# Holding the query product in PSUM while its three bf16 parts are taken

## The chip, the cores and the metric

One core of one Trainium2 chip runs the whole kernel. The metric is the device time of one execution in microseconds (us). TensorE (PE) does the matmuls, VectorE (DVE) and ScalarE (ACT) the element-wise work, GpSimd (POOL) the gathers and scatters by index, SyncE (SP) issues most of the other DMAs.

## What is computed

Two layers follow each other on x, 8 batches of 256 tokens of 128 features. Each is a cross-attention (16 heads of 8 features, 64 keys a batch) and a mixture of experts in which each token goes to its two best experts. Cut to what matters here:

```python
def _L0_xattn_ref(x, y, Wq, Wk, Wv, Wp, bp):
    q = _split_heads(x @ Wq)            # no bias, and x @ Wp + bp at the end
    ...
def _L1_xattn_ref(query, key, value, pad_mask, subsq_mask, Wq, bq, Wk, bk, Wv, bv):
    q = (query @ Wq.T + bq).reshape(n, s, H, d).transpose(0, 2, 1, 3)
    ...
    att = jnp.einsum('bhsd,bhtd->bhst', q, k) / jnp.sqrt(jnp.float32(d))
    att = jnp.where(pad_mask == 0, jnp.float32(-1000000000.0), att)
    att = jnp.where(subsq_mask == 0, jnp.float32(-1000000000.0), att)
    ...
x = x + _L0_xattn_ref(_layernorm(x), ctx_1024, ...)
x = x + _L0_ffn_ref(_layernorm(x), ...)      # 16 experts, hidden 256, top 2
x = x + _L1_xattn_ref(_layernorm(x), ctx_1024, ctx_1024, mask_B, mask_1, ...)
x = x + _L1_ffn_ref(_layernorm(x), ...)      # 8 experts, hidden 512, top 2, capacity
```

In layer 1 a query whose every key is masked weighs all keys alike. The kernel calls it dead and sets its q to 0, bias included.

## The kernel before

The scores are taken in float32 quality from bf16 matmuls: q and k are each split into three bf16 parts (high, middle, low), which DMAs lay out as 96 rows (`qst`, `kst`). For q the split is a chain: `q_product` makes a batch's q in the PSUM bank PJ (128 features x 256 queries); `q_high` (ACT) copies it to bf16 `qh`; `rest_query` (DVE) takes `qr` = q - qh; `q_middle` (ACT) copies `qr` to bf16 `qm`; `low_query` (DVE) writes `ql` = qr - qm. In layer 1 DVE first writes `qf` = (q + bq) * live (`bias_query`), and the split starts from `qf`. SP then issues the DMAs from qh, qm and ql into `qst`, in its program's order.

Batches are numbered n = 8 L + b over both layers. The kernel is a hand-written program for each engine. Attention runs in iterations i of one batch each. In iteration i PE and ACT go through a list `order(L)` of (function, offset): the softmax numerators of batch i (`scores_T` 0 to 3 on PE, their exponentials `weights` 0 to 3 on ACT), the maxima of batch i+1 (`scores` 0 to 3 on PE, `maximum` 0 to 3 on DVE, into two banks in turn, so that `scores` u waits for `maximum` u-2), the query of batch i+2, and the output, projection (`project`, layer 0, into PJ as well), residual, router and ranks of batches i-1 and i-2. DVE has its own list, `iteration` or `second_iteration`. Before PE overwrites a bank it waits for the reader that `read[bank]` names. `ln` (ACT) to `rs` (DVE, `newton`) is the inverse standard deviation of a normalisation, `shift` is -mean * rs, and `normal` (ACT) writes xn = x * rs + shift.

Between the two attentions lies the block stage, layer 0's experts: 62 blocks of 128 rows in slots s = 0 to 63. In a slot PE does `turn(s)` (a transpose of the block's rows), `hidden(s-1)` and `result(s-2)`; ACT copies the transposed rows (`xbT`) and applies bias and activation (`oT`), DVE rounds weights and adds the output bias. Pieces of layer 1's start stand at fixed slots behind `if s == ...`: the q products of n = 8 and 9 on PE at s = 50 and 56, their parts on ACT and DVE at s = 51 to 61. Behind the attention of layer 1 come PE warm-up matmuls and layer 1's experts, which the change doesn't touch.

## Time and profile before

| | |
|---|---|
| time, median of 3 runs | 345.64 us (345.32 to 347.68) |
| profiled execution | 348.94 us, of which the span of instructions is 347.1 us |
| busy, of the span | PE 270.0 us (78%), DVE 232.5 (67%), ACT 181.6 (52%), POOL 144.7 (42%) |
| mean granted TensorE clock | 0.923 |
| stages, us from the span's start | prologue 0 to 27, attention of layer 0 to 105, block stage to 196, attention of layer 1 to 284, experts of layer 1 to 347 |

The shares are averages over stages with different limits, so a stage is read by itself. The three executions differ among themselves by 0.7%.

### The profile page before, as it was taken

To read this page: it belongs to the slowest core of one execution; us is meant where nothing else is said; L and a number is where in the kernel's file an instruction comes from. 1 tells how busy PE (TensorE), PEld (TensorE's weight loads), DVE (VectorE), ACT (ScalarE), POOL (GpSimd) and SP (SyncE) were. 2 spreads that over 40 slices of the span, in tenths; PEclk is the share of its full clock that TensorE was granted. 3 is DMA by queue.
4 is the path that set the end of the run, shared out by engine and by line. 5 is a ranking of instruction groups with operands and counts; after the bars stand their busy time and mean duration, and the time that the engine had idled before them with its cause. 6 is when DMAs were issued, how large, how long until landed. Compare 5 with 4: busy or idle time off the path is not lost.

```text
span 347.1 us, 7726 instructions
## 1 busy us (share of the span) xinstructions
PE 270.0 (78%) x2153; PEld 202.3 (58%) x2169; DVE 232.5 (67%) x945; ACT 181.6 (52%) x515; POOL 144.7 (42%) x176
## 2 busy tenths in 40 slices
PE   7488839888877979888999866788888649899600
PEld 2245526565555879677989634556655323799600
DVE  7867748888875767658867718999887840253324
ACT  2456725766555746556778525677664430565200
...
GB/s 190 98 64 56 179 212 177 178 223 217 210 323 134 70 94 92 153 116 122 165 164 124 93 83 146 193 80 129 136 137 217 42 52 66 107 30 39 40 131 248
DMA packets 66906, 46.24 MB, mean 133 GB/s; under 512 B 8624, under 2 KB 62256, under 8 KB 66864
## 3 DMA queue, kind: packets, MB, share of 16 engines
...
q10 hardware_dynamic: 1136, 0.66, 1.0%
...
## 4 chain that ended last, share of the span: by engine, by line
PE 44%; DVE 24%; DMA 8%; SPq 8%; issue 7%; ACT 6%; DVEq 1%; POOL 1%; POOLq 0%; ACTq 0%
PE ps L826 8%; PE ps L817 7%; DVE mx L1022 5%; SPq L433 4%; PE ps L894 4%; PE ps L903 4%; PE ps L532 3%; DMA qst<-ql 2%; DMA w<-ys 2%; PE ps L725 2%; PE ps L807 2%; DVE xl L1231 2%; PE ps L628 2%; PE ps L666 2%; PE ps L681 1%
## 5 line engine op out<-in xcount | busy, mean ns | idle before, releaser
L1022 DVE TENSOR_REDUCE mx<-ps 128x8 bf16<-128x512 f32 x64 | 43.0, 683 | 13.3 <-PE ps L628 13.0
L1891 POOL DMA_INDIRECT xs<-xl,slot x32 | 31.5, 984 | 46.7 <-DVE slot L1193 38.7
L1927 POOL DMA_INDIRECT hT<-ys,yrow x32 | 33.4, 1044 | 33.5 <-issue 26.2
L1819 ACT ACTIVATE oT<-ps,b 128x128 f32<-128x128 f32 x124 | 38.8, 364 | 16.0 <-PE ps L817 14.6
L1728 ACT ACTIVATE pT<-ps 128x512 f32<-128x512 f32 x64 | 37.6, 593 | 16.9 <-PE ps L667 16.1
L826 PE MATMUL ps<-w,oT 128*128 x248 | 41.5, 291 | 0.9 <-ACT oT L1819 0.3
L817 PE MATMUL ps<-xbT,w1b 128*128 128x128 f32 x248 | 38.8, 279 | 1.2 <-DVE yb L1523 0.9
L1916 POOL DMA_INDIRECT xs<-xl,slot x32 | 31.7, 992 | 13.4 <-issue 7.9
L826 PEld LDWEIGHTS ps<-w,oT 128*128 128x128 f32 x248 | 32.8, 192 | 5.7 <-issue 4.8
L817 PEld LDWEIGHTS ps<-xbT,w1b 128*128 128x128 f32 x248 | 33.2, 195 | 2.5 <-ACT xbT L1663 1.8
L628 PE MATMUL ps<-kst,qst 128*128 128x128 bf16 x256 | 25.3, 231 | 9.3 <-DMA qst<-ql 6.2
L667 PE MATMUL ps<-qst,kst 128*128 128x256 bf16 x128 | 32.5, 280 | 0.0
L1663 ACT ACTIVATE xbT<-ps 128x128 f32<-128x128 f32 (+1 forms) x70 | 20.1, 288 | 23.6 <-PE ps L807 11.6
L1523 DVE TENSOR_TENSOR yb<-ps,b 128x128 f32<-128x128 f32 x62 | 17.9, 289 | 19.3 <-PE ps L826 18.9
L628 PEld LDWEIGHTS ps<-kst,qst 128*128 128x128 bf16 x256 | 19.9, 104 | 15.0 <-issue 7.9
...
L1515 DVE COPY w1b<-w 128x256 f32 x62 | 18.6, 302 | 5.8 <-issue 3.3
L1872 ACT ACTIVATE hT<-ps,b 128x256 f32<-128x256 f32 x32 | 14.2, 474 | 11.7 <-PE ps L894 11.7
L532 PE MATMUL ps<-onesb 128*128 128x512 bf16 x54 | 18.8, 526 | 1.1 <-DVE onesb L930 1.1
L1982 POOL TENSOR_TENSOR x<-x,bp 128x256 f32<-128x256 f32 x8 | 6.4, 800 | 31.2 <-DMA xs<-hT 30.6
L681 PE MATMUL ps<-pT,vb 128*32 128x256 f32 x256 | 17.2, 384 | 1.5 <-ACT pT L1728 1.4
L807 PE MATMUL ps<-ident,xb 128*128 128x128 f32 x62 | 17.3, 281 | 1.1 <-DMA xb<-xs 1.1
...
## 6 DMA issues: line engine op xcount, KB each, us to landing
...
```

The costliest lines, as they stand in the source:

```text
L532: mm(bank[:, :], m.onesb[:], m.onesb[:].unsqueeze(1).broadcast_to([P, 4, P]))
L628: i = mm(o[:, c * P:(c + 1) * P], m.qst[:, n % 3, 4 * g + c, t * P:(t + 1) * P], m.kst[:, b, 4 * g + c, :, :], start=(L == 0), stop=True, ...
L667: i = mm(o, m.kst[:, b, 2 * u + c, :, :], m.qst[:, n % 3, 2 * u + c, :], start=False, stop=True, skip_group_check=True)
L807: pe.transpose(PA[J % 2][:, 0:P], m.xb[:, J % U, 0:D], m.ident[:]).then_inc(sem.bx_ps, 1)
L817: i = mm(to_bank(J)[:, g * P:(g + 1) * P], m.w1b[:, J % 4, g * P:(g + 1) * P], m.xbT[:, J % 2, 0:P])
L826: i = mm(to_bank(J)[:, F0:F0 + D], m.h0[:, J % 2, g * P:(g + 1) * P], m.w2_0[:, g, bass.ds(e * D, D)], start=(g == 0), stop=(g == 1))
L1022: dve.tensor_reduce(m.mx[:, n % 2, u // 2, 8 * (u % 2):8 * (u % 2) + 8], PA[u % 2][:].rearrange("p (h k) -> p h k", h=8), AX.X, ALU.max).t ...
L1728: fn(m.pT[:, 2 * u:2 * u + 2, :].rearrange("p c q -> p (c q)"), PT_[u % 2][:], ACT.Exp, scale=SCALE).then_inc(sem.pT_ok, 1)
L1819: i = fn(m.h0[:, J % 2, g * P:(g + 1) * P], [PT_[0], PT_[1], PO][J % 3][:, g * P:(g + 1) * P], ACT.Relu, bias=m.b1_0[:, bass.ds(e, 1), g])
L1891: pool.indirect_dma_start(xs0[b // SPLIT], bass.IndirectOffsetOnAxis(ap=m.slot[:, 2 * b + t, k:k + 1], axis=0), m.xl[:, b % XLB, 0, t, 0:D ...
L1916: pool.indirect_dma_start(xs1, bass.IndirectOffsetOnAxis(ap=m.slot[:, 2 * b + t, k:k + 1], axis=0), xl[:, k, t, :], None, bounds_check=E1N ...
L1927: pool.indirect_dma_start(m.yl[:, b % 4, k, t, :], None, ys0[b // SPLIT], bass.IndirectOffsetOnAxis(ap=m.yrow[:, 2 * b + t, k:k + 1], axis=0),
```

## The change

For the batches n = 2 to 15 the q product stays in PJ until it is split. A new `rest` on PE multiplies the negated bf16 identity `m.less` by `qh` and accumulates into PJ, which leaves q - qh there; ACT copies `qm` out of PJ; a second `rest` subtracts `qm`, and a new ACT copy, `q_low`, writes `ql`. DVE's `rest_query` and `low_query` remain for n = 0 and 1 alone. The reader that PE waits for before it overwrites PJ is now `ql_ok`. In layer 1 the bias is added in PSUM by three one-row matmuls (its bf16 parts `bqs`, times the row `live`), and `bias_query` goes. So that a dead query's product is 0, the normalisation of layer 1 uses `rl` = rs * `lc`, where `lc` is `live` turned into columns by 16 small matmuls (s = 34) and one DVE instruction (s = 38). `live_scale` computes `rl` ahead of each `shifts`, one more small DVE instruction for each batch of layer 1.

```diff
             def q_product(L, b):
...
                 after_read("PJ")
-                read["PJ"] = (sem.qf_ok, b + 1) if L else (sem.qr_ok, n + 1)
-                mm(PJ[:, 0:S], wq[L][:], m.xnT[:, n % 2, :]).then_inc(sem.q_ps, 1)
+                read["PJ"] = (sem.qr_ok, n + 1) if n < 2 else (sem.ql_ok, n + 1)
+                if n == B:
+                    pe.wait_ge(sem.bq_ok, 1)
+                i = mm(PJ[:, 0:S], wq[L][:], m.xnT[:, n % 2, :], start=True, stop=(L == 0), skip_group_check=True)
+                i = i if L == 0 else [mm(PJ[:, 0:S], m.bqs[:, part, :], m.live[0:1, b, :], start=False, stop=(part == 2),
+                                         skip_group_check=True) for part in range(3)][-1]
+                i.then_inc(sem.q_ps, 1)
+
+            def rest(L, b, part):
+
+                n = B * L + b
+                if n == 2 and part == 0:
+                    pe.wait_ge(sem.less_ok, 1)
+                pe.wait_ge([sem.qh_ok, sem.qm_ok][part], n + 1)
+                mm(PJ[:, 0:S], m.less[:], [m.qh, m.qm][part][:, n % 2, :], start=False, stop=True,
+                   skip_group_check=True).then_inc(sem.rest_ps, 1)
...
             def live_columns():
 
+                after_read("PM")
+                read["PM"] = (sem.lc_ok, 1)
+                for t in range(NT):
+                    i = mm(PM[:, t:t + 1], m.keep[:, t // QT, t % QT * P:(t % QT + 1) * P], m.onesb[0:S2, 0:1])
+                i.then_inc(sem.lc_ps, 1)
...
+                if s == 34:
+                    live_columns()
...
+                if s in (52, 58):
+                    rest(1, (s - 52) // 6, 0)
+                if s in (54, 60):
+                    rest(1, (s - 54) // 6, 1)
...
-            def bias_query(b):
-                n = B + b
-                dve.wait_ge(sem.q_ps, n + 1)
-                dve.wait_ge(sem.live_ok, 4)
-                stt(m.qf[:, n % 2, :], PJ[:, 0:S], m.bq[:, 0:1], m.live[:, b, :], ALU.add, ALU.mult).then_inc(sem.qf_ok, 1)
...
+            def live_scale(b):
+                p = b % 2
+                at["scale"] = mark(tt(m.rl[:, p, :], m.rs[:, 0, p, :], m.lc[:, b, :], ALU.mult))
...
+                if s == 24:
+                    query_bias()
+                if s == 38:
+                    live_columns()
...
+            def q_low(L, b):
+                n = B * L + b
+                act.wait_ge(sem.rest_ps, 2 * n - 2)
+                copy(m.ql[:, n % 2, :], PJ[:, 0:S]).then_inc(sem.ql_ok, 1)
```

`query_bias` is five DVE instructions on one row of 128. ACT's `q_low` stands between `weights` 2 and 3 in layer 0, behind `weights` 3 in layer 1, and at s = 56 and 62 in the block stage, at each slot's end.

Where the matmuls land in PE's program is shown at three places. First the block stage at slot 52, with the two ends of its neighbours (L807 `turn`, L817 `hidden`, L826 `result`; ISA rows only set a register). Before:

```order
L807 MATMUL ps<-ident,xb 128x128 [waits xb_in4,bxT_ok]
L817 MATMUL ps<-xbT,w1b 128x128 [waits by_ok,bw_ok,bxT_ok]
L817 MATMUL ps<-xbT,w1b 128x128
L826 ISA [waits bh_ok,table_ok]
L826 MATMUL ps<-w_0,oT 128x128
L826 ISA
L826 MATMUL ps<-w_0,oT 128x128
L807 MATMUL ps<-ident,xb 128x128 [waits xb_in5,bxT_ok]
```

After, with `turn`, `hidden` and `result` at L837, L847 and L856:

```order
L837 MATMUL ps<-ident,xb 128x128 [waits xb_in4,bxT_ok]
L847 MATMUL ps<-xbT,w1b 128x128 [waits by_ok,bw_ok,bxT_ok]
L847 MATMUL ps<-xbT,w1b 128x128
L856 ISA [waits bh_ok,table_ok]
L856 MATMUL ps<-w_0,oT 128x128
L856 ISA
L856 MATMUL ps<-w_0,oT 128x128
L637 MATMUL ps<-qh,less 128x256 [waits qh_ok]
L837 MATMUL ps<-ident,xb 128x128 [waits xb_in5,bxT_ok]
```

The next slot's `turn` now stands behind a matmul that waits for ACT's `qh`.

Second, an iteration of layer 1's attention on PE, from `q_product` (L609) to `scores` 3 (L625, L628; L666 and L667 are `scores_T`, L635 `warm_rows`). Before:

```order
L609 MATMUL ps<-xnT,wq 128x256 [waits qf_ok,xnT_ok]
L625 MATMUL ps<-sel,mb 128x512 [waits mx_ok]
L628 MATMUL ps<-kst,qst 128x128 x4
L666 MATMUL ps<-mb,sel 128x256 [waits pT_ok]
...
L635 MATMUL ps<-sel,onesb 128x512 [waits xnT_ok]
L635 MATMUL ps<-sel,onesb 128x512 x2
L666 MATMUL ps<-mb,sel 128x256 [waits pT_ok]
...
L625 MATMUL ps<-sel,mb 128x512 [waits mx_ok]
L628 MATMUL ps<-kst,qst 128x128 x4
```

After, with `scores_T` at L695 and `scores` at L654 and L657:

```order
L626 MATMUL ps<-xnT,wq 128x256 [waits ql_ok,xnT_ok]
L627 MATMUL ps<-live,bqs 128x256 x3
L654 MATMUL ps<-sel,mb 128x512 [waits mx_ok]
L657 MATMUL ps<-kst,qst 128x128 x4
L637 MATMUL ps<-qh,less 128x256 [waits qh_ok]
L695 MATMUL ps<-mb,sel 128x256 [waits pT_ok]
...
L664 MATMUL ps<-sel,onesb 128x512 [waits xnT_ok]
L664 MATMUL ps<-sel,onesb 128x512 x2
L637 MATMUL ps<-qm,less 128x256 [waits qm_ok]
L695 MATMUL ps<-mb,sel 128x256 [waits pT_ok]
...
L654 MATMUL ps<-sel,mb 128x512 [waits mx_ok]
```

`scores` 3, for which DVE's last maximum waits, now stands behind both `rest`s and so behind both ACT copies.

Third, an iteration of layer 0's attention on PE from `scores` 3 (L628) past `project` (L706). Before:

```order
L628 MATMUL ps<-kst,qst 128x128 [waits mx_ok]
L628 MATMUL ps<-kst,qst 128x128 x3
L706 MATMUL ps<-wp,attT 128x128 [waits qr_ok,attT_ok,in_small]
L706 MATMUL ps<-wp,attT 128x128
L666 MATMUL ps<-rm,sel 128x256 [waits pT_ok]
```

After:

```order
L637 MATMUL ps<-qm,less 128x256 [waits qm_ok]
L657 MATMUL ps<-kst,qst 128x128 [waits mx_ok]
L657 MATMUL ps<-kst,qst 128x128 x3
L735 MATMUL ps<-wp,attT 128x128 [waits ql_ok,attT_ok,in_small]
L735 MATMUL ps<-wp,attT 128x128
L695 MATMUL ps<-rm,sel 128x256 [waits pT_ok]
```

`project` waits for the last part of the same iteration's q (`ql_ok`) instead of for DVE's first difference (`qr_ok`).

## Rows read from the trace of the kernel before

**Rows 1.** The chain of waits from 178 to 196, by line

```profile
by line: PE ps L826 45.2%; PE ps L817 36.0%; PE ps L807 7.9%; PE ps L609 4.8%; PE ps L599 4.1%; issue 3.0%; ACT xn L1681 1.4%; DVEq L1523 0.3%
```

**Rows 2.** PE in the block stage, slots 53 to 61: start us, us

```profile
183.38 0.27 PE L807 MATMUL ps<-ident,xb 128*128 128x128 f32 x1
185.95 0.27 PE L807 MATMUL ps<-ident,xb 128*128 128x128 f32 x1
188.22 0.60 PE L609 MATMUL ps<-xnT,wq 128*128 128x256 f32 x2
190.92 0.27 PE L807 MATMUL ps<-ident,xb 128*128 128x128 f32 x1
191.93 0.27 PE L807 MATMUL ps<-ident,xb 128*128 128x128 f32 x1
193.20 0.27 PE L807 MATMUL ps<-ident,xb 128*128 128x128 f32 x1
```

**Rows 3.** Windows: us, busy us (count) of PE, PEld, DVE, ACT, POOL, PEclk, DMA share, GB/s

```profile
51.50:54.50 3.00, 2.97 (x17) 2.35 (x18) 1.77 (x5) 0.98 (x2) 0.00 (x0) 0.50 0.89 242
226.00:254.00 28.00, 23.72 (x243) 17.26 (x244) 26.26 (x112) 21.00 (x58) 12.86 (x19) 1.00 0.46 124
```

**Rows 4.** DVE: the residual in that iteration, then maxima of layer 1

```profile
76.86 0.41 DVE L1205 TENSOR_TENSOR x<-x,ps 128x256 f32<-128x256 f32 x1
...
234.92 0.69 DVE L1022 TENSOR_REDUCE mx<-ps 128x8 bf16<-128x512 f32 x1
...
238.79 0.69 DVE L1022 TENSOR_REDUCE mx<-ps 128x8 bf16<-128x512 f32 x1
...
244.06 0.68 DVE L1022 TENSOR_REDUCE mx<-ps 128x8 bf16<-128x512 f32 x1
...
262.19 0.68 DVE L1022 TENSOR_REDUCE mx<-ps 128x8 bf16<-128x512 f32 x1
...
265.53 0.69 DVE L1022 TENSOR_REDUCE mx<-ps 128x8 bf16<-128x512 f32 x1 [0.71 <-PE ps L628]
```

**Rows 5.** The chain of waits in layer 1's first iterations: start us, us, what

```profile
212.68 2.96 DMA qst<-ql
...
219.59 0.11 PE ps L666
```

**Rows 6.** PE at three places: idle before and its releaser in brackets

```profile
51.53 1.01 PE L628 MATMUL ps<-kst,qst 128*128 128x128 bf16 x8 [4.92 <-DMA qst<-ql]
75.43 0.68 PE L706 MATMUL ps<-wp,attT 128*128 128x128 f32 x4
161.72 0.30 PE L807 MATMUL ps<-ident,xb 128*128 128x128 f32 x1 [1.13 <-DMA xb<-xs]
```

**Rows 7.** ACT in an iteration of layer 0

```profile
74.65 0.38 ACT L1663 ACTIVATE attT<-ps 128x256 f32<-128x256 f32 x1
...
78.11 0.30 ACT L1671 ACTIVATE ln<-mv,eps 128x4 f32<-128x4 f32 x1 [0.41 <-DVE mv L1040]
```

**Rows 8.** Groups of instructions by form: count | busy us, mean ns | idle before, releaser

```profile
L1162 DVE SCALAR_TENSOR_TENSOR qf<-ps,bq,live 128x256 f32<-128x256 f32 x8 | 3.8, 478 | 2.9 <-PE ps L609 2.6
L1174 DVE TENSOR_TENSOR ql<-qr,qm 128x256 bf16<-128x256 f32 x16 | 6.7, 418 | 1.0 <-ACT qm L1663 1.0
L1728 ACT ACTIVATE pT<-ps 128x512 f32<-128x512 f32 x64 | 37.6, 593 | 16.9 <-PE ps L667 16.1
```

**Rows 9.** ACT in the block stage, slots 52 to 61

```profile
183.57 0.42 ACT L1663 ACTIVATE qh<-qf 128x256 bf16<-128x256 f32 x1
186.18 0.43 ACT L1663 ACTIVATE qm<-qr 128x256 bf16<-128x256 f32 x1
188.16 0.63 ACT L1819 ACTIVATE oT<-ps,b 128x128 f32<-128x128 f32 x2 [0.28 <-PE ps L817]
191.03 0.42 ACT L1663 ACTIVATE qh<-qf 128x256 bf16<-128x256 f32 x1
193.73 0.40 ACT L1663 ACTIVATE qm<-qr 128x256 bf16<-128x256 f32 x1
```

More of the change, by code:

```diff
@@ L66, in tensors @@
     m.identb = sb("identb", [P, P], BF16)
+    m.less = sb("less", [P, P], BF16)
     m.upper = sb("upper", [P, P], BF16)
@@ L87, in tensors @@
     m.bp = sb("bp", [P, P])
-    m.bq = sb("bq", [P, 1])
+    m.bqf = sb("bqf", [1, P])
+    m.bqs = sb("bqs", [1, 3, P], BF16)
+    m.lc = sb("lc", [P, B, QT])
+    m.rl = sb("rl", [P, 2, QT])
     m.bk = sb("bk", [P, 1])
@@ L783, in order @@
                     return [(scores_T, 0, 0), (scores, 1, 0), (scores, 1, 1), (xn_transpose, 2), (scores_T, 0, 1), (q_product, 2),
-                            (scores, 1, 2), (att_transpose, -1), (scores_T, 0, 2), (ranks, -2), (scores, 1, 3),
+                            (scores, 1, 2), (att_transpose, -1), (rest, 2, 0), (scores_T, 0, 2), (ranks, -2), (rest, 2, 1), (scores, 1, 3),
                             (project, -1), (scores_T, 0, 3), (first_half, -2), (max_transpose, 1), (values, 0), (warm_rows, None),
@@ L787, in order @@
                 return [(scores_T, 0, 0), (scores, 1, 0), (xn_transpose, 2), (scores_T, 0, 1), (scores, 1, 1), (q_product, 2),
-                        (scores, 1, 2), (scores_T, 0, 2), (warm_rows, None), (scores_T, 0, 3), (scores, 1, 3), (ranks, -2),
+                        (scores, 1, 2), (rest, 2, 0), (scores_T, 0, 2), (warm_rows, None), (rest, 2, 1), (scores_T, 0, 3),
+                        (scores, 1, 3), (ranks, -2),
                         (max_transpose, 1), (values, 0), (xl_transpose, -1), (o_transpose, 0), (router, -1)]
@@ L988, in live_queries, with live_columns, query_bias @@
                    ALU.min).then_inc(sem.live_ok, 1)
+            def live_columns():
+                dve.wait_ge(sem.lc_ps, 1)
+                ts(m.lc[:], PM[:, 0:NT].rearrange("p (b t) -> p b t", b=B), 1.0, None, ALU.min).then_inc(sem.lc_ok, 1)
+                dve.wait_ge(sem.lc_ok, 1)
+            def query_bias():
+                bh, bm, bl = (m.bqs[:, part, :] for part in range(3))
+                then(copy(bh, m.bqf[:]))
+                then(tt(m.bqf[:], m.bqf[:], bh, ALU.subtract))
+                then(copy(bm, m.bqf[:]))
+                then(tt(m.bqf[:], m.bqf[:], bm, ALU.subtract))
+                copy(bl, m.bqf[:]).then_inc(sem.bq_ok, 1)
             def mask_rows(g):
@@ L1166, in rest_query @@
                 dve.wait_ge(sem.qh_ok, n + 1)
[L1167 removed]
+                tt(m.qr[:, n % 2, :], PJ[:, 0:S], m.qh[:, n % 2, :], ALU.subtract).then_inc(sem.qr_ok, 1)
             def low_query(L, b):
@@ L1241, in second_rows @@
                 j.then_inc(sem.pair_ok, 1)
+            def live_scale(b):
+                p = b % 2
+                at["scale"] = mark(tt(m.rl[:, p, :], m.rs[:, 0, p, :], m.lc[:, b, :], ALU.mult))
             def shifts(L, b):
                 p = (B * L + b) % 2
-                stt(m.shift[:, p, :], m.mv[:, 0, p, :, 0], -1.0, m.rs[:, 0, p, :], ALU.mult, ALU.mult).then_inc(sem.norm_ok, 1)
+                if L:
+                    need(at["scale"])
+                stt(m.shift[:, p, :], m.mv[:, 0, p, :, 0], -1.0, m.rl[:, p, :] if L else m.rs[:, 0, p, :], ALU.mult,
+                    ALU.mult).then_inc(sem.norm_ok, 1)
             def iteration(L, i):
-                done_, add, scored, query, fresh = i - 2, i - 1, i + 1, i + 2, i + 3
+                done_, add, scored, fresh = i - 2, i - 1, i + 1, i + 3
                 def first_table(*parts):
@@ L1283, in iteration @@
                     running(0, done_)
-                if on(query):
-                    rest_query(0, query)
                 first_table(8)
@@ L1289, in iteration @@
                 first_table(9)
-                if on(query):
-                    low_query(0, query)
                 if on(done_):
@@ L1318, in second_iteration @@
             def second_iteration(L, i):
-                done_, add, scored, query, fresh, then_fresh = i - 2, i - 1, i + 1, i + 2, i + 3, i + 4
+                done_, add, scored, fresh, then_fresh = i - 2, i - 1, i + 1, i + 3, i + 4
                 if on(add):
@@ L1338, in second_iteration @@
                     add_mean(1, add)
-                if on(query):
-                    bias_query(query)
                 if on(done_):
@@ L1344, in second_iteration @@
                     maximum(1, scored, 1)
-                if on(query):
-                    rest_query(1, query)
                 if on(scored):
                     maximum(1, scored, 2)
-                if on(query):
-                    low_query(1, query)
                 if on(scored):
@@ L1356, in second_iteration @@
                     newton(1, i)
+                if on(fresh):
+                    live_scale(fresh)
                 late = then_fresh < LATE
@@ L1486, in _ @@
             copy(m.identb[:], m.ident[:])
+            ts(m.less[:], m.ident[:], -1.0, None, ALU.mult).then_inc(sem.less_ok, 1)
             copy(m.upper[:], m.upperf[:])
@@ L1612, in _ @@
                     newton(1, (s - 46) // 6 - 3)
+                    live_scale((s - 46) // 6)
                     shifts(1, (s - 46) // 6)
-                if s in (51, 57):
-                    bias_query((s - 51) // 6)
-                if s in (53, 59):
-                    rest_query(1, (s - 53) // 6)
-                if s in (55, 61):
-                    low_query(1, (s - 55) // 6)
                 if s in (59, 60):
@@ L1856, in _ @@
                     q_middle(1, (s - 54) // 6)
+                if s in (56, 62):
+                    q_low(1, (s - 56) // 6)
             maxima(1, 0)
```

34 lines of the change are left out of this document (20 added, 14 removed).

## The prediction

> **What bounds the kernel now.** I read the granted clock and the windows first, then the chain of waits of each stage, then the rows of the engines that the change touches. Three stages hold it.
>
> In the block stage the chain from 178 to 196 is PE's own matmuls: L826, L817, L807, L609 and L599 make 98% of it [rows 1]. From slot 53 on nearly every `turn` starts where the slot before ended; from 183.38 to 193.20 PE gets through eight slots, a q product and a transpose in 9.82 us, some 1.14 us a slot, and the shortest, 190.92 to 191.93, is 1.01 [rows 2]. Whatever PE waits or works there moves the end.
>
> In layer 1's attention DVE is busy 26.26 of 28.00 us and PE 23.72, at a granted clock of 1.00 [rows 3]. The last maximum of an iteration starts at 238.79, the first of the next at 244.06: 5.27 us later, filled with DVE's small work; from the end of the first maximum (234.92 + 0.69) to the start of the last it is 3.18 [rows 4]. A second loop is about as long: q product, its parts, SP's issues, the landing of 2.96 us [rows 5], scores, next q product. In the iterations of layer 0 the end is set by a chain over all three engines: attT, `project`, the residual at 76.86, moments, `ln` at 78.11, for which ACT waits 0.41 [rows 4, 6, 7].
>
> **What DVE is spared.** For n = 2 to 15 `low_query` at 0.418 [rows 8] and `rest_query`, much the same shape and work, go; in layer 1 `bias_query` at 0.478 too [rows 8]. That is about 0.8 us for each of six batches and 1.3 us for each of eight. It is worth something only where DVE is late. In the block stage DVE is not in the chain [rows 1], so it is worth 0 there.
>
> **What PE and ACT get.** Each batch: two rests on PE, 256 columns in bf16. Such a matmul takes 0.11 from its start to the next one's [rows 5]; I take 0.2 with its own weight load where that can't run ahead, 0.11 as the lower end. ACT gets one copy more; a copy of this size out of PSUM takes 0.38 [rows 7], and those out of SBUF took 0.40 to 0.43 [rows 9], so the two old copies become no dearer. Three bias matmuls in each of eight batches are 0.11 each. More than their length counts that PE must now wait for ACT in the middle of its program, twice a batch, with all its later matmuls queued behind, and that the next user of PJ waits for ACT's third copy.
>
> **Block stage, +4.4.** I lay ACT's rows beside PE's, as if ACT kept its times. `rest` 0 of n = 8 stands ahead of the `turn` of 183.38 [rows 2], and `qh` ends at 183.57 + 0.42 = 183.99 [rows 9]: a wait of 0.61. `rest` 1 stands ahead of the `turn` of 185.95, `qm` ends at 186.61: 0.66. The q product of n = 9 at 188.22 now waits for `q_low` of n = 8, which follows `oT` (188.16 + 0.63, and 0.38 less the usual overlap of two activations gives about 189.1): 0.87. `rest` 0 of n = 9: 191.45 against 190.92, 0.53. `rest` 1: 194.13 against 193.20, 0.93. Together 3.6. Four rests at 0.2 and six bias matmuls at 0.11 add 1.46, which makes 5.06. Some comes back: after a wait ACT, DVE and the row DMAs are ahead, and a slot can then take 1.01 instead of 1.14, ten slots 1.3 at most. Going slot by slot I keep half of it, since ACT's own `oT` and `xbT` shift with PE: the delay is 1.0 behind s = 52, 1.8 behind 54, 2.7 behind 56, 3.4 behind 58 and 4.4 behind 60. Bounds: 3.2, if all 1.3 comes back, each rest costs 0.11 and the copies out of PSUM end 0.04 earlier each, and 5.2 if nothing does. The value is nearer the upper end since the waits themselves are read from two columns of rows.
>
> The Trainium skill (PSUM — Partial Sum Buffer, section Engine vs sequencer instructions) says that only weight loads overtake, while matmuls start and complete in program order. That speaks against this change and agrees with the trace in so far as no later matmul there starts ahead of a waiting one [rows 2]. Were a rest's weight load always drawn ahead by it, each would cost 0.11, and the block stage 4.0 in place of 4.4.
>
> **The small work of layer 1's start, +0.3 (0 to 0.6).** `live_scale` is one instruction more between `rs` and `shift`, on the way to xn at three slots: like its neighbours, under 0.2 each, of which only the one of n = 8 can meet PE. `query_bias`, five short DVE instructions at s = 24, has the slack of one slot: 0 to 0.3. The 16 one-column matmuls of `live_columns` at s = 34 cost between 0 and 16 x 0.11 = 1.8; near there PE waits 1.13 for its rows from DMA anyway [rows 6], a wait which covers most, and one column is far shorter than 256, so I take 0. The making of `m.less` is one instruction in the prologue beside DMA waits: 0.
>
> **Attention of layer 0, +1.7 (0 to 2.2).** In the iteration of 73.5, `attT` ends at 74.65 + 0.38 = 75.03 [rows 7], and `qm` can follow at once (its source is PJ, `rest` 0 being done): 75.41 instead of 75.73. `rest` 1 is done by about 75.8, but ACT has an exponential of `weights` ahead of `q_low`, 0.593 long [rows 8]; `q_low` ends near 76.34. `project` started at 75.43 [rows 6] and now starts there, +0.9. Behind it the residual stood at 76.86 with other DVE work ahead of it [rows 4]; now it can't start before 77.1, +0.24. ACT is later too, by `q_low` and by a `scores_T` 3 that stands behind `project`: `ln` moves from 78.11 [rows 7] to about 78.5. What DVE saves in the iteration, 0.8, is lost in waiting for these. By the same replay for i = 2 to 5: 0.55, 0.49, 0.44 and 0.2. Iterations 0 and 1 wait for the q DMAs (PE idle 4.92 ahead of 51.53 [rows 6]), so they hide it. Lower end 0: the DVE relief pays for the delay. Upper end: 0.55 four times.
>
> **Attention of layer 1, +3.0 (0 to 4.2).** `scores` 2 waits for the first maximum; `maximum` 3 waits for `scores` 3, and between stand `rest` 0, `scores_T` 2, warm rows, `rest` 1 and `scores_T` 3. The last full iteration before had no query: there DVE's last maximum starts at 265.53, 2.66 after the end of the first (262.19 + 0.68), and waited 0.71 for PE [rows 4]. So PE needs 2.66 for this piece with nothing of a query in it. With the change `rest` 0 pushes `scores_T` 2 by 0.2; its exponential (0.6) stands on ACT ahead of `qm` (0.38); `rest` 1 waits for that, and only then come `scores_T` 3 and `scores` 3. That makes 3.45. The loop of DVE is then 0.69 + 3.45 + 5.27 + 0.1 for `live_scale` = 9.51. Before it was 244.06 - 234.92 = 9.14 [rows 4]; +0.37 for four of them, 1.5. Once, in the first full iteration, which is bound by its transfer, the last maximum falls 1.5 later by the same replay, since there the two copies and rests come right behind the q product. Sum 3.0. In words: DVE gives up 1.3 us of work per iteration and waits longer than that. Lower end 0: ACT takes `qm` in time and the relief pays; upper end: 4.2, the waits also delay the parts' transfer, whose third part leaves ACT some 0.4 after SP would have issued it by that replay.
>
> **Sum.** 4.4 + 0.3 + 1.7 + 3.0 = 9.4 on the profiled execution (348.94, of which 347.1 span), 2.7%. The median of the runs is 345.64, 1% below it, so I take 9.3 there: 355.0. Experts of layer 1: nothing.
>
> **Rivals.** The bound of what this kernel's measurement can tell from no change is 1%, 342.2 to 349.1.
>
> A. Only the block stage pays. DVE's relief balances the new waits in both attentions, as it can if PE's idle time between `scores` takes the rests (PE is idle 4.3 of 28 us in layer 1 [rows 3]). 345.64 + 4.7 = 350.3. Against it stands that the idle time lies behind `scores` 3, not ahead of it.
>
> B. The other side: DVE's relief decides. DVE's 94% in layer 1 [rows 3] speaks for it. If ACT serves both copies before PE comes to the rests, which holds from the point where `qm` is done before `scores_T` 3 is due, layer 0 gains up to its 0.8 in four iterations, 3.2, and layer 1 some 0.2 in each of five, for there the loop over the transfer (2.96 of landing [rows 5]) bounds it: -4.2; with 0.7 left in the block stage for ten bare matmuls at 0.11, less what slots win back, 342.1. In the block stage this asks that ACT run a slot ahead, and its rows say that it ends each copy 0.5 to 0.9 after PE's next `turn` [rows 2, 9].
>
> C. The block stage pays as forecast, layer 0 nothing, layer 1 gains 0.5 an iteration because PE's gap there is filled from elsewhere: 345.64 + 4.7 - 2.5 = 347.8, no change.
>
> D. The clock. Behind the wait of 4.92 for q [rows 6] the granted clock was 0.50 in the 3 us that followed, with PE busy 2.97 of them [rows 3]; at full clock this work is half as long, so such a stretch costs about 1.5. Waits of up to 1.13 [rows 6] were followed by none. The new waits are up to 0.9, but several lie close together; if two of them bring a half clock, +3: 358.0. [...]
>
> **How the numbers follow.** The forecast has 0.69, A 0.12, C 0.08, B 0.05, D 0.06. The predicted time is the forecast's, 355.0. Its terms span 3.2 to 12.2, that is 348.8 to 357.8. The range of 8 in 10 takes in A and C besides, and leaves out B, D and the corner in which all terms are at their upper ends together: 347.5 to 357.8. Faster by over 1% is B alone: 0.05. Within 1%: C and the lowest corner of the forecast, 0.11. Slower: 0.84.
>
> **What would show it.** In the block stage: `turn`s behind s = 52, 54, 58 and 60 with an idle time named ACT qh or qm, the q product of n = 9 with one named ACT ql, and a stage 4 us longer. In layer 0: `project` waiting for `ql`, iterations 0.2 to 0.55 longer. In layer 1: maxima 3 that wait 1 us or more for `scores`, DVE below 85% busy, a period of 9.5. I am wrong if ACT's copies turn out earlier than in the rows, since without `bias_query` `qh` no longer waits for DVE; if `scores_T` 3 is not what PE has to wait with; or if rests cost well over 0.2 because PE must drain ahead of a matmul that accumulates into a bank just read.

## The result and the profile after

The changed kernel took 363.48 us in the median of four runs (360.62 to 365.99) beside 346.55 for the kernel before: ratio 1.0487, 95% interval 1.0397 to 1.0577, 16.9 us. The forecast was 355.0, 347.5 to 357.8. Measured twice more, on two different chips, the same kernel came to 358.9 and 359.98 us beside 347.1 and 347.88, ratios 1.0335 (1.027 to 1.0401) and 1.0316 (1.0256 to 1.0376). It is slower by 12 to 17 us, the forecast said 9.

The busy lines of the changed kernel's profile, first measurement, span 361.4 us:

```profile
PE 281.0 (78%) x2221; PEld 205.9 (57%) x2237; DVE 224.3 (62%) x924; ACT 186.2 (52%) x529; POOL 145.2 (40%) x176
```

DVE gave up 8.2 us of work, PE has 11.0 more. To find the place I read the same marks in every trace: the starts of the q products (the forecast used those in its iterations too) and of the `turn`s of slots 49 and 61. In us:

| stage | before | changed, first / second / third trace | forecast of the difference |
|---|---|---|---|
| start to q product n = 2 | 29.85 | 28.86 / 29.66 / 28.77 | 0 |
| q product n = 2 to 7, layer 0 | 53.40 | 55.20 / 55.74 / 55.47 | +1.7 |
| q product n = 7 to 8 | 97.42 | 97.83 / 97.89 / 97.66 | +0.3 |
| slot 49 to slot 61 | 14.85 | 20.46 / 20.48 / 20.48 | +4.4 |
| slot 61 to q product n = 10 | 14.11 | 13.60 / 12.03 / 12.07 | 0 |
| q product n = 10 to 11 | 10.11 | 12.07 / 9.64 / 9.65 | +1.5 |
| mean of the next four periods | 9.11 | 10.15 / 10.15 / 10.16 | +0.37 each |
| q product n = 15 to the end | 93.3 | 95.1 / 95.3 / 94.3 | 0 |
| span | 347.1 | 361.4 / 359.0 / 356.8 | +9.4 |

The q product of n = 8 stands 2.3 behind the `turn` of slot 49, so those 2.3 are in two of the rows. Some rows hold stretches at half clock, and the trace of the kernel before does too; they are told under "The clock" below. The profiled executions of e4, e11 and e14 below ran in a slower state than the other runs of their kernels, so no stage is read from the first two, and of e14 its last periods alone. No variant was faster than the kernel before.

**Block stage.** PE in the changed kernel, n = 8 and 9 (L637 `rest`, L837 `turn`, L626 and L627 q product and bias):

```profile
185.81 0.28 PE L637 MATMUL ps<-qh,less 128*128 128x256 bf16 x1 [0.40 <-ACT qh L1705]
185.93 0.28 PE L837 MATMUL ps<-ident,xb 128*128 128x128 f32 x1
...
189.25 0.28 PE L637 MATMUL ps<-qm,less 128*128 128x256 bf16 x1 [0.52 <-ACT qm L1705]
189.37 0.28 PE L837 MATMUL ps<-ident,xb 128*128 128x128 f32 x1
...
192.64 0.67 PE L626 MATMUL ps<-xnT,wq 128*128 128x256 f32 x2 [0.77 <-ACT ql L1705]
193.25 0.50 PE L627 MATMUL ps<-live,bqs 1*128 1x256 bf16 x3
...
196.54 0.28 PE L637 MATMUL ps<-qh,less 128*128 128x256 bf16 x1 [0.37 <-ACT qh L1705]
...
199.95 0.28 PE L637 MATMUL ps<-qm,less 128*128 128x256 bf16 x1 [0.79 <-ACT qm L1705]
```

ACT beside it:

```profile
185.36 0.39 ACT L1705 ACTIVATE qh<-ps 128x256 bf16<-128x256 f32 x1
...
188.79 0.40 ACT L1705 ACTIVATE qm<-ps 128x256 bf16<-128x256 f32 x1
...
192.11 0.38 ACT L1705 ACTIVATE ql<-ps 128x256 bf16<-128x256 f32 x1
```

These are the waits that the forecast read from [rows 2] and [rows 9]: `rest` 0, `rest` 1 and the second q product each stand idle for the copy ahead of them, 0.40, 0.52 and 0.77, then 0.37 and 0.79 for n = 9. A copy ends at 185.75, the rest starts at 185.81. The stall is longer than its idle time says, for the slot behind it starts late on ACT as well. A rest itself takes 0.12 to the next matmul's start (185.81 to 185.93), and its weight load adds nothing to that. The weight loads (PEld) there:

```profile
185.80 0.10 PEld L637 LDWEIGHTS ps<-qh,less 128*128 128x128 bf16 x1 [0.59 <-ACT qh L1705]
185.87 0.14 PEld L837 LDWEIGHTS ps<-ident,xb 128*128 128x128 f32 x1
```

The rest's own load waits for `qh` as the rest does (185.80); the load of the `turn` behind it starts while the rest runs (185.87). The three bias matmuls take 0.42 (193.25 to the `turn` behind them).

**Layer 1.** The windows' columns are those of [rows 3]; first the stretch in which the changed kernel's first full iteration ran, then three periods:

```profile
209.00:219.00 10.00, 8.05 (x35) 4.79 (x37) 2.08 (x3) 3.05 (x8) 7.56 (x9) 0.54 0.30 77
235.00:266.00 31.00, 26.66 (x255) 18.04 (x256) 23.40 (x111) 21.69 (x61) 12.07 (x19) 1.00 0.39 110
```

DVE is at 23.40 of 31.00 us, 75% against 94% in [rows 3], and the periods are longer. What the chain of waits consists of, before (226 to 254):

```profile
by line: DVE mx L1022 23.0%; issue 9.1%; DVE qf L1162 4.8%; PE ps L689 4.7%; DVE qr L1167 4.5%; PE ps L628 4.3%; DVE xl L1231 4.3%; DVE st L1035 4.2%; DVE ql L1174 3.6%; PE ps L681 3.4%; PE ps L666 3.2%; PE ps L725 3.2%; PE ps L667 3.1%; AC
```

and in the changed kernel (235 to 266):

```profile
by line: PE ps L657 10.4%; PE ps L695 9.3%; PE ps L696 9.3%; PE ps L654 7.3%; DVE mx L1073 6.7%; PE ps L718 6.0%; ACT pT L1780 5.8%; PE ps L637 4.8%; PE ps L626 4.7%; PE ps L754 4.5%; PE ps L627 4.1%; issue 3.5%; DVE xl L1274 3.4%; PE ps L7
```

DVE's maxima, `qf`, `qr` and `ql` gave way to PE's scores, rests, q product and bias. One iteration of the changed kernel on PE (L654 `scores`, L695 `scores_T`):

```profile
245.96 0.65 PE L626 MATMUL ps<-xnT,wq 128*128 128x256 f32 x2
246.54 0.50 PE L627 MATMUL ps<-live,bqs 1*128 1x256 bf16 x3
246.97 0.39 PE L654 MATMUL ps<-sel,mb 128*128 128x512 bf16 x1
...
247.51 0.28 PE L637 MATMUL ps<-qh,less 128*128 128x256 bf16 x1
247.63 0.27 PE L695 MATMUL ps<-mb,sel 128*128 128x256 bf16 x1
...
249.20 0.28 PE L637 MATMUL ps<-qm,less 128*128 128x256 bf16 x1 [0.32 <-ACT qm L1705]
249.32 0.27 PE L695 MATMUL ps<-mb,sel 128*128 128x256 bf16 x1
...
249.75 0.38 PE L654 MATMUL ps<-sel,mb 128*128 128x512 bf16 x1
```

on DVE:

```profile
245.49 0.68 DVE L1073 TENSOR_REDUCE mx<-ps 128x8 bf16<-128x512 f32 x1
...
246.82 1.49 DVE L1073 TENSOR_REDUCE mx<-ps 128x8 bf16<-128x512 f32 x2
250.39 0.69 DVE L1073 TENSOR_REDUCE mx<-ps 128x8 bf16<-128x512 f32 x1 [2.08 <-PE ps L657]
```

and the two activations ahead of `rest` 1 on ACT:

```profile
248.27 0.60 ACT L1780 ACTIVATE pT<-ps 128x512 f32<-128x512 f32 x1 [0.81 <-PE ps L696]
248.76 0.38 ACT L1705 ACTIVATE qm<-ps 128x256 bf16<-128x256 f32 x1
```

The same stretch on PE before the change (L609 q product, L625 and L628 `scores`):

```profile
235.71 0.65 PE L609 MATMUL ps<-xnT,wq 128*128 128x256 f32 x2
236.19 0.38 PE L625 MATMUL ps<-sel,mb 128*128 128x512 bf16 x1
...
238.37 0.39 PE L628 MATMUL ps<-kst,qst 128*128 128x128 bf16 x4
```

and DVE ahead of the last maximum:

```profile
238.40 0.42 DVE L1174 TENSOR_TENSOR ql<-qr,qm 128x256 bf16<-128x256 f32 x1
```

PE ends `scores` 3 at 238.76, DVE its `ql` at 238.82, and the last maximum starts at 238.79 [rows 4]: the two engines arrived together, so PE had no slack here although DVE was 94% busy. The maximum started 3.08 after the q product. Now it is 250.39 - 245.96 = 4.43. The 1.35 are on PE: q product to `scores` 2 takes 1.01 instead of 0.48, +0.53 for the bias; `rest` 0 and its gap +0.2; ahead of `rest` 1 PE is idle for `qm`, which stands behind an exponential on ACT, and with the rest that is +0.6. DVE waits 2.08 for it. From the last maximum to the next q product it is 5.78 where it was 5.97, so this period grew by 1.16, the mean by 1.04.

**Layer 0.** PE, then ACT, then DVE, in the iteration at 73.9:

```profile
76.82 0.68 PE L735 MATMUL ps<-wp,attT 128*128 128x128 f32 x4 [0.51 <-ACT ql L1705]
```

```profile
76.29 0.38 ACT L1705 ACTIVATE ql<-ps 128x256 bf16<-128x256 f32 x1
```

```profile
77.54 0.42 DVE L1248 TENSOR_TENSOR x<-x,ps 128x256 f32<-128x256 f32 x1 [0.50 <-PE ps L735]
```

`project` waits 0.51 for `ql`, the residual 0.50 for `project`. `ql` ends at 76.67 where the forecast, from a q product 0.4 earlier, had 76.34.

**The clock.** In the first trace the window from 209 to 219 shows a granted clock of 0.54, from 214 to 219 0.50, the lower of the two levels (1.2 GHz): PE was busy 8.05 us with 35 matmuls. The third trace of the same kernel in the same window, at 1.00, the upper level (2.4 GHz):

```profile
209.00:219.00 10.00, 6.82 (x62) 4.18 (x62) 4.28 (x13) 4.55 (x12) 7.56 (x9) 1.00 0.40 98
```

PE's longest idle time ahead of it was nearly the same in both, a wait for a transfer of q. First and third trace:

```profile
210.73 0.59 PE L654 MATMUL ps<-sel,mb 128*128 128x512 bf16 x1 [1.93 <-DMA qst<-ql]
210.64 0.38 PE L654 MATMUL ps<-sel,mb 128*128 128x512 bf16 x1 [1.89 <-DMA qst<-ql]
```

With the half clock goes the difference between 12.07 and 9.65 us for that iteration and between 13.60 and 12.07 for the row ahead of it, some 4 of the first trace's 14.3. The kernel before has such stretches in its trace as well: its slot 12 ran at 0.62 (3.14 us, in the changed kernel 1.90 to 1.99 at 1.00), and from slot 61 to the q product of n = 11 it had 0.91 and 0.95. Its rows there are too long for a yardstick. The kernel of e12 ran through both at 1.00 and took 12.41 and 9.15; beside these the changed kernel's second and third traces are 0.4 shorter in the one row and 0.5 longer in the other. The changed kernel's three traces for their part have slots 1 and 2 at half clock, 1.2 us longer than before. Over the sixteen timed runs of this kernel the time follows the mean granted clock, from 365.99 us at 0.923 to 356.04 at 0.947.

### The profile page after: what moved, and what is told of

The parts are those of the page before. It is cut to its first block, busy times and chain, and to the rows that moved or that the text cites. A ratio compares the mean times of both kernels' runs of the same rounds, so it can differ in the third digit from the quotient of the medians.

```text
span 361.4 us, 7833 instructions
## 1 busy us (share of the span) xinstructions
PE 281.0 (78%) x2221; PEld 205.9 (57%) x2237; DVE 224.3 (62%) x924; ACT 186.2 (52%) x529; POOL 145.2 (40%) x176
## 4 chain that ended last, share of the span: by engine, by line
PE 53%; DVE 11%; ACT 10%; DMA 9%; issue 7%; SPq 7%; POOL 2%; ACTq 1%; DVEq 1%; POOLq 0%
PE ps L856 7%; PE ps L847 7%; PE ps L930 4%; PE ps L939 3%; PE ps L695 3%; SPq L440 3%; PE ps L696 3%; PE ps L657 3%; PE ps L710 3%; ACT pT L1780 3%; PE ps L718 2%; PE ps L626 2%; DMA w<-ys 2%; DVE mx L1073 2%; PE ps L837 2%
## 5 line engine op out<-in xcount | busy, mean ns | idle before, releaser
L1981 POOL DMA_INDIRECT hT<-ys,yrow x32 | 34.7, 1084 | 37.9 <-issue 30.7
L856 PE MATMUL ps<-w,oT 128*128 x248 | 41.1, 289 | 1.2 <-ACT oT L1871 0.6
L847 PE MATMUL ps<-xbT,w1b 128*128 128x128 f32 x248 | 39.6, 283 | 0.8 <-ACT xbT L1705 0.7
L1970 POOL DMA_INDIRECT xs<-xl,slot x32 | 31.4, 981 | 13.3 <-issue 7.9
L856 PEld LDWEIGHTS ps<-w,oT 128*128 128x128 f32 x248 | 32.9, 193 | 6.0 <-issue 5.6
L847 PEld LDWEIGHTS ps<-xbT,w1b 128*128 128x128 f32 x248 | 33.8, 197 | 2.0 <-ACT xbT L1705 1.1
L657 PE MATMUL ps<-kst,qst 128*128 128x128 bf16 x256 | 25.1, 229 | 6.9 <-DMA qst<-ql 4.5
L657 PEld LDWEIGHTS ps<-kst,qst 128*128 128x128 bf16 x256 | 19.8, 103 | 13.2 <-issue 6.3
L837 PE MATMUL ps<-ident,xb 128*128 128x128 f32 x62 | 17.4, 284 | 0.8 <-DMA xb<-xs 0.8
L539 PE MATMUL ps<-onesb 128*128 128x512 bf16 x54 | 16.9, 486 | 1.1 <-DVE onesb L966 1.1
```

The source lines that it names most:

```text
L657: i = mm(o[:, c * P:(c + 1) * P], m.qst[:, n % 3, 4 * g + c, t * P:(t + 1) * P], m.kst[:, b, 4 * g + c, :, :], start=(L == 0), stop=True, ...
L837: pe.transpose(PA[J % 2][:, 0:P], m.xb[:, J % U, 0:D], m.ident[:]).then_inc(sem.bx_ps, 1)
L847: i = mm(to_bank(J)[:, g * P:(g + 1) * P], m.w1b[:, J % 4, g * P:(g + 1) * P], m.xbT[:, J % 2, 0:P])
L856: i = mm(to_bank(J)[:, F0:F0 + D], m.h0[:, J % 2, g * P:(g + 1) * P], m.w2_0[:, g, bass.ds(e * D, D)], start=(g == 0), stop=(g == 1))
L1970: pool.indirect_dma_start(xs1, bass.IndirectOffsetOnAxis(ap=m.slot[:, 2 * b + t, k:k + 1], axis=0), xl[:, k, t, :], None, bounds_check=E1N ...
L1981: pool.indirect_dma_start(m.yl[:, b % 4, k, t, :], None, ys0[b // SPLIT], bass.IndirectOffsetOnAxis(ap=m.yrow[:, 2 * b + t, k:k + 1], axis=0),
```

## The experiments

The variants share a switch: batches n in a tuple `OLD` are split on DVE at the places in its program where the kernel before did it, the others in PSUM.

```diff
+OLD = (...)
-                read["PJ"] = (sem.qr_ok, n + 1) if n < 2 else (sem.ql_ok, n + 1)
+                read["PJ"] = (sem.qr_ok, OLD.index(n) + 1) if n in OLD else (sem.ql_ok, n + 1)
...
             def rest(L, b, part):
+                if n in OLD:
+                    return
...
             def rest_query(L, b):
+                if n not in OLD:
+                    return
```

The last kernel has `OLD` = 0 to 15. **e1**, `OLD` = 0 to 7.

> Layer 0's batches are split on DVE as before, layer 1 as in the changed kernel. Theory of the waits: what layer 0 lost (PE 2.3 us late at the start of the block stage) was already given back there, 0.4 by slot 35, so this kernel is at most 0.5 to 1 us below the changed one, ratio to before 1.045. Rival, the extra matmul work itself costs wherever it stands: 12 rests and DVE's relief are gone, and the kernel is some 3 us below the changed one, ratio 1.04.

Measured 359.99 us, 1.0409 (1.0343 to 1.0476), the rival's place, though the interval takes in both. The trace speaks for the rival as well: from q product 2 to 7 it has 52.53 us, the changed kernel 55.20 to 55.74, so layer 0 gets 2.7 to 3.2 back. That from q product 2 to 8 it is 152.1, only 0.9 to 1.5 below the changed kernel, comes from slot 12, which ran at a granted clock of 0.53 (3.60 us instead of 1.90 to 1.99). The theory, that the block stage had already given layer 0's loss back, isn't borne out.

**e2**, `OLD` = 0, 1, 8, 9.

> Only n = 8 and 9, whose product falls in the block stage, are split on DVE; their bias stays as three matmuls. Theory of the waits: slots 50 to 61 took 5.9 us more in the changed kernel, of which the six bias matmuls make about 1.0; 4.5 to 5 come back, ratio 1.035. Rival, extra matmul work: four rests at 0.12 come back, 0.5 us, ratio 1.047.

357.66 us, 1.0317 (1.0254 to 1.038). Slots 49 to 61 take 16.16 us instead of 20.48: 4.3 for four rests and the waits around them, 1.3 remain over before, for six bias matmuls and the small parts. By the stage the rival (0.5) is out; the ratio alone, beside the later measurements of the changed kernel, would not show it.

**e3**, `OLD` = 0, 1, 10 to 15.

> n = 10 to 15 are split on DVE, bias by matmul, the rest as in the changed kernel. Theory of the waits: an iteration of layer 1 goes from 10.2 back to about 9.3 (9.05 plus part of the bias matmuls, which also stand ahead of the copy qh), so 5 us come back, ratio 1.033. Rival, DVE: its 0.8 us more an iteration are added to a busy engine again and the period stays near 10.0, ratio 1.045.

357.39 us, 1.0312 (1.0247 to 1.0377). Its last three periods are 9.39, 9.40 and 9.34, where the changed kernel has 10.21, 10.21 and 10.15. Giving DVE 0.8 us an iteration of work back makes the iteration 0.8 shorter. From q product to last maximum:

```profile
240.55 0.65 PE L628 MATMUL ps<-xnT,wq 128*128 128x256 f32 x2
244.18 0.69 DVE L1077 TENSOR_REDUCE mx<-ps 128x8 bf16<-128x512 f32 x1 [0.16 <-PE ps L661]
```

That is 3.63, where the kernel before has 3.08 and the changed one 4.43. So the 1.35 divide into 0.55 for the three bias matmuls and 0.80 for the rests and their waits.

**e4**, `OLD` = all.

> All batches are split on DVE; what is left of the change is the bias by three matmuls, live_columns, live_scale and query_bias. Theory of the waits: block stage +1.0 for six bias matmuls on the chain, layer 1 within 1 us of before since DVE is spared 0.48 and PE given 0.52 an iteration; ratio 1.003 to 1.006. Rival, the small parts and the bias matmuls carry much of the loss: eight times 0.5 on PE's chain and more, ratio 1.012 to 1.02.

348.56 us, 1.005 (0.998 to 1.012). Nearly the whole loss belongs to the split in PSUM, and what is left is within what bias and small parts explain.

**e5**, the steps on PE a slot later, `OLD` = 0, 1:

```diff
-                if s in (50, 56):
-                    q_product(1, (s - 50) // 6)
-                if s in (52, 58):
-                    rest(1, (s - 52) // 6, 0)
-                if s in (54, 60):
-                    rest(1, (s - 54) // 6, 1)
+                if s in (50, 57):
+                    q_product(1, (s - 50) // 6)
+                if s in (53, 59):
+                    rest(1, (s - 53) // 6, 0)
+                if s in (55, 61):
+                    rest(1, (s - 55) // 6, 1)
```

> The changed kernel with PE's steps of n = 8 and 9 in the block stage moved one slot later (rests at s = 53, 55, 59 and 61, the second q product at 57); the same work, ACT's program as it was. Theory of the waits: ACT's copies end 0.4 to 0.9 after PE's next turn, so one slot later nothing waits, and the rests cost four times 0.12; about 4.5 us of the changed kernel's 16.9 come back, ratio 1.036. Rival, the rests cost by their presence (their own time, PSUM traffic, more matmuls on a full engine): nothing comes back, ratio 1.048.

357.68 us, 1.0325 (1.0264 to 1.0387). Slots 49 to 61 take 16.42 us. PE (L641 `rest`):

```profile
184.86 0.27 PE L641 MATMUL ps<-qh,less 128*128 128x256 bf16 x1
...
187.65 0.27 PE L641 MATMUL ps<-qm,less 128*128 128x256 bf16 x1
```

ACT:

```profile
183.95 0.39 ACT L1727 ACTIVATE qh<-ps 128x256 bf16<-128x256 f32 x1
...
186.75 0.38 ACT L1727 ACTIVATE qm<-ps 128x256 bf16<-128x256 f32 x1
```

`qh` ends at 184.34, half a microsecond before its rest, and none of the four rests of this stage has an idle time ahead of it. The same matmuls, with `rest` 1 of n = 9 just behind the `turn` of slot 61, cost 0.3 where they cost 4.3; from that `turn` to the q product of n = 10 it is 12.50, 0.4 to 0.5 more than in the changed kernel's second and third traces. As a time, the ratio is hardly below the second and third measurement of the changed kernel; such intervals, 1.2% wide and on different chips, can't carry a difference of 1%, and the stage is what shows it.

**e6**, layer 1's list on ACT:

```diff
-(q_high, 2), (weights, 0, 2), (q_middle, 2),
+(q_high, 2), (q_middle, 2), (weights, 0, 2),
```

> In layer 1's iterations ACT copies qm ahead of the exponential of scores_T 2 instead of behind it; PE's program stays. Theory of the waits: PE's wait of 0.3 to 0.5 for qm ahead of rest 1 goes, the period of layer 1 falls from 10.2 to 9.7, 2.5 us in all, ratio 1.041. Rival, DVE or the landing of ql sets the period by now: within 0.5 us of the changed kernel, 1.047.

356.15 us, 1.0265 (1.0178 to 1.0352). Three of four periods are 9.59, 9.79 and 9.74 (the other 10.23). PE no longer waits for `qm` (no idle time ahead of the second row, 1.19 behind `rest` 0; in the changed kernel 1.69):

```profile
231.24 0.27 PE L641 MATMUL ps<-qh,less 128*128 128x256 bf16 x1
...
232.43 0.27 PE L641 MATMUL ps<-qm,less 128*128 128x256 bf16 x1
```

**e7**, one bias matmul of three (`for part in range(2, 3)`), so q lacks two parts of its bias.

> The changed kernel with one bias matmul in place of three for each batch of layer 1 (two of the bias's three parts are left out of q). Measured so far, three of them take 0.50 between the q product and the next matmul. If they stand on the chain in both the block stage and the iterations: 8 times 0.33 = 2.7 us come back, ratio 1.041. If PE has slack around them: under 1 us, 1.047.

358.32 us, 1.0327 (1.025 to 1.0404). Periods 9.87 to 10.07, 0.15 shorter each; slots 49 to 61 20.28. Two matmuls are worth 0.15 an iteration, not 0.33: the product to the next matmul is 0.79 with one (e10) and 1.01 with three, so the first costs 0.3 and the further ones 0.11 each. Why the first is dearer stands in the weight loads, changed kernel and kernel before:

```profile
246.97 0.10 PEld L654 LDWEIGHTS ps<-sel,mb 128*128 128x128 bf16 x1 [0.21 <-issue]
235.98 0.10 PEld L625 LDWEIGHTS ps<-sel,mb 128*128 128x128 bf16 x1
```

Before, the weights of `scores` 2 were loaded at 235.98, 0.21 ahead of its matmul (236.19). Behind the one-row matmuls the same load starts only with its matmul (246.97), and so does the first bias matmul's own (both at 246.54).

**e8**, `OLD` = all, and the bias by one matmul of three rows:

```diff
-[mm(PJ[:, 0:S], m.bqs[:, part, :], m.live[0:1, b, :], start=False, stop=(part == 2),
-    skip_group_check=True) for part in range(3)][-1]
+mm(PJ[:, 0:S], m.bqs[:], m.live[0:3, b, :], start=False, stop=True, skip_group_check=True)
```

> All batches are split on DVE, and layer 1's bias comes by a single matmul of three rows (three more small DVE instructions once, at s = 24). If the bias matmuls are what is left of the loss, the ratio falls from 1.005 to about 1.000 or, since DVE is spared 0.48 an iteration, to 0.997. If live_columns and live_scale are what is left: 1.004.

The three rows are made by three more small DVE instructions at s = 24. 348.46 us, 1.0059 (1.0018 to 1.0099). The last three periods are 9.18, 9.17 and 9.12, as before the change, though DVE is spared `bias_query`. On DVE:

```profile
238.24 0.42 DVE L1231 TENSOR_TENSOR ql<-qr,qm 128x256 bf16<-128x256 f32 x1 [0.34 <-ACT qm L1731]
238.83 0.69 DVE L1081 TENSOR_REDUCE mx<-ps 128x8 bf16<-128x512 f32 x1 [0.17 <-PE ps L662]
```

DVE waits for `qm` (0.34) and for `scores` (0.17): most of what it is spared turns into waits. Not all, for the periods stay level although the bias matmul adds 0.3 on PE. From the last maximum to the next q product it is 5.72 to 5.77 in these periods, before 5.97 to 6.02; e3 (split on DVE) and the changed kernel (split in PSUM) have 5.72 to 5.78 there. So some 0.25 a period comes back with the change of the bias, and what the split spares DVE adds nothing to it.

**e10**, the edits of e5 and e6 and e8's bias together, `OLD` = 0, 1.

> All batches from n = 2 on still hold q in PSUM, but the three waits are mended together: PE's steps of the block stage one slot later, qm ahead of the exponential in layer 1, the bias as one matmul of three rows. Theory of the waits: 4.5 to 5 us from the block stage, 0.8 to 0.9 an iteration in layer 1 and 1 from the bias in the block stage; what stays is layer 0 (2 to 2.7 us) and 0.12 a rest; ratio 1.008 to 1.015. Rival, the edits returned the same time twice (they overlap): ratio above 1.02.

354.27 us, 1.0228 (1.0177 to 1.0278). Below the changed kernel's three ratios, yet in the place of the rival (above 1.02) and not of the theory. The stages show each edit at its own price: slots 49 to 61 16.03, last periods 9.58, 9.58 and 9.52 against 9.21, 9.05 and 9.11. On DVE:

```profile
237.79 0.68 DVE L1081 TENSOR_REDUCE mx<-ps 128x8 bf16<-128x512 f32 x1
...
239.12 1.28 DVE L1081 TENSOR_REDUCE mx<-ps 128x8 bf16<-128x512 f32 x2
242.06 0.69 DVE L1081 TENSOR_REDUCE mx<-ps 128x8 bf16<-128x512 f32 x1 [1.66 <-PE ps L662]
```

With every wait for ACT ahead of a rest gone, DVE still stands idle 1.66 before the last maximum, so the work that the split spares it is worth nothing here. These stages promise some 2 us more than the ratio gives. Some 0.5 to 1 us of it is the three-row bias, by slots 24 to 31, which take 12.57 here, 11.54 in e5 and 11.74 to 12.03 in the changed kernel. To make its rows at s = 24 keeps DVE from 145.54 to 147.86, 2.32 us, where the one-row form takes 1.25 in e5 (145.73 to 146.98); in slot 28 PE then waits 1.22 for DVE's `yb`, and the slot takes 3.82 us against 2.53 in e5 and 3.03 to 3.34 in the changed kernel. It is as long in e8 (3.65) and e12 (3.83). The rest is open; in this profiled execution the granted clock from slot 61 to the q product of n = 11 was 0.93 and 0.92, so that stretch took 24.1 us where the changed kernel had 21.7.

**e11**, the same with `OLD` = 0 to 7.

> As the mended kernel, with layer 0's batches split on DVE. Theory of the waits: another 2 to 2.7 us less, ratio 1.002 to 1.008; it is not below before, because the loop of layer 1 goes over PE, which has 0.35 more an iteration, so that DVE's 1.3 us are idle time. Rival, DVE's relief is worth something once the waits are gone: ratio 0.990 to 0.997.

352.05 us, 1.0121 (1.0054 to 1.0187). That is above the 1.002 to 1.008 of the theory, though the interval reaches into it, and the interval excludes the rival, by which DVE's relief pays. Layer 0 on DVE is worth some 2 to 4 us (352.05 against 354.27 in the medians, 1.0121 against 1.0228).

**e12**, e8 without `live_columns` and `live_scale` (dead queries keep their q).

> All batches split on DVE, bias by one matmul of three rows, and live_columns and live_scale left out (the q of dead queries of layer 1 is not set to 0). The kernel with them is at 1.0059. If these small parts are what is left: 0.998 to 1.002. If the bias matmul is: unchanged, 1.005.

348.83 us, 1.0058 (1.0016 to 1.0099), unchanged against e8. The small parts are not what is left. Slots 49 to 61 take 15.71 in e8 and 15.55 here against 14.85, so the bias matmul's 0.7 to 0.9 there is some of the 2 us; the rows made at s = 24 (see e10) are 0.7 besides, by slots 24 to 31, which take 12.66 in e8 and 11.99 before.

**e9** and **e13**, the changed kernel unaltered.

> The changed kernel itself, unaltered, as the yardstick on the chip of the mended ones. Whatever the theory: ratio to before between 1.040 and 1.050. If it comes out near 1.03, the differences of the single edits were read too large against the first measurement.

> The changed kernel unaltered, a third measurement. If the clock's share (stretches at half clock that come in some executions and not in others) set the first ratio, 1.049, and not the kernel, this is near the second, 1.030 to 1.040. If the first was the kernel's own, 1.045 to 1.052.

They came to 1.0335 and 1.0316, below what e9 was expected to give and within what e13 was. The first measurement lies higher by what stretches at half clock can make. And as was said ahead of e9, the differences of the single edits were read too large against it: e2, e3, e5 and e7 have 1.031 to 1.033, no lower than the unaltered kernel here. What they give back is shown by their stages alone. As times the steps are clear where kernels were measured side by side on one chip: 358.90 (e9), 354.27 (e10), 352.05 (e11), 348.83 (e12), with 347.10 for the kernel before.

**e14**, layer 1's list on PE, `scores` 2 ahead of the q product and `scores_T` 2 ahead of `rest` 0:

```diff
-(scores, 1, 1), (q_product, 2), (scores, 1, 2), (rest, 2, 0), (scores_T, 0, 2),
+(scores, 1, 1), (scores, 1, 2), (q_product, 2), (scores_T, 0, 2), (rest, 2, 0),
```

> In layer 1's list of PE, scores 2 stands ahead of the q product and scores_T 2 ahead of rest 0; nothing else of the changed kernel is altered. The prediction's step (scores 2 waits for the first maximum, the q product is done by then) would give no change in the period or a shorter gap before max 3 by up to 0.1. The theory in its place (q product and bias matmuls, 1.0 us, stand on PE's path from the transposes of xn to the last scores): maximum 2 moves 1.0 earlier, but the last maximum and the period of 10.15 move only by what scores_T 2 gains on its exponential, 9.6 to 10.0; q's parts leave later, so that a wait for their landing may take the gain back.

364.09 us, 1.0439 (1.0384 to 1.0494), slower than the kernel it varies. The last three periods are 10.28, 10.30 and 10.21. The 9.6 to 10.0 of the theory was wrong. The iteration at 260:

```profile
258.92 0.68 DVE L1077 TENSOR_REDUCE mx<-ps 128x8 bf16<-128x512 f32 x1
259.65 0.39 PE L658 MATMUL ps<-sel,mb 128*128 128x512 bf16 x1
263.89 0.69 DVE L1077 TENSOR_REDUCE mx<-ps 128x8 bf16<-128x512 f32 x1 [2.33 <-PE ps L661]
```

There `scores` 2 now starts right at the first maximum's end (259.60), as the prediction's step has it, and still the last maximum comes 4.29 later (263.89), in the changed kernel 4.22: the q product and its bias stand on PE between the two in either order. The product's place among the scores is no way out.

## Why the prediction was wrong

- **The direction and the mechanism held.** PE waits for ACT's copies ahead of the rests, in the places that were named, and the relief of DVE that the split gives buys nothing: rivals A, B and C are out. What came back, some 0.25 a period of layer 1, goes with `bias_query` (e8).
- **Block stage, +4.4 forecast, +5.6 measured.** Two terms are mis-sized. What comes back: half of 1.3 was given back in the sum, and nothing was in the traces (from slot 61 to the first scores of layer 1 it is 4.2 us, before 4.3). And the bias: the split of the loss is 4.3 for rests and waits (e2) and 1.3 for six bias matmuls and the small parts, forecast at 0.66 and nothing. That a rest costs 0.12 and not 0.2 was on the other side. The Trainium skill (PSUM — Partial Sum Buffer, section Engine vs sequencer instructions) says that a weight load can overlap matmuls in flight. The trace agrees for the load of the `turn`, which starts at 185.87 while the rest runs from 185.81; the rest's own load isn't ahead of the wait for `qh`, and still the rest costs 0.12.
- **Small work, +0.3, and layer 0, +1.7.** In the traces of the changed kernel layer 0 has +1.8 to +2.3 and the row behind it +0.2 to +0.5, together 2.2 to 2.8; e1 gives layer 0 2.7 to 3.2. Held in kind, and somewhat small in size.
- **Layer 1, +3.0 forecast, +4.7 to +5.7 measured (4 x 1.04, the stretch behind, less 0.5): the step that failed.** The forecast let `scores` 2 wait for the first maximum, with the q product already done, as in the iteration of 262 that had no query [rows 4]. In an iteration with a query `scores` 2 starts at 246.97, 0.8 after that maximum's end (246.17), because q product and bias matmuls, 1.0 us, stand on PE between them. The iteration read as a model lacked the very work on which the change sits. So 3.45 was in truth 4.2, and a period rose by 1.04 and not by 0.37. The part behind `scores` 2 was sized right: 3.45 - 2.66 = 0.79 forecast, and measured 3.42 (246.97 to 250.39) against 2.60 (236.19 to 238.79). Wrong was the start: the three bias matmuls, 0.53 a period, were in no term of it, and the 0.52 by which 2.66 lies below 3.18 was taken for slack that hides a part of the waits, when it is the q product (0.48): PE had less than 0.1 to spare there before. Two smaller errors lie in it: the last stretch, from q product 15 on, was taken at 0 and is 1.1 to 2.0 longer (what of that is the change's isn't shown); and of the 1.5 for the first full iteration no more than 0.5 was there (9.65 against 9.15 in e12; the 10.11 before was partly at half clock).
- **The clock, rival D.** A half clock did come in the first trace, but not where D put it. The new idle times of 0.3 to 0.8 ahead of the rests were followed by full clock (1.00 from slot 49 to 61 in all three traces and from 235 to 266). The half clock came behind a wait for a transfer that the kernel before has too, and with the same code it did not come there in the other two. It widens the spread of the measured times; I gave it 0.06 and put it outside the range.

The range failed even for the lower of the three measurements: 358.9 lies above 357.8. With layer 1 at its measured 4.7 to 5.7, the block stage at 5.6 and the rest as forecast, the sum is 12.3 to 13.3; the later two measurements show 11.8 and 12.1. That they meet so nearly is in part luck, since half-clock stretches of 1 to 2 us stand on both sides of the differences.
